# Earlier keys and values in a cross attention, latent products from the keys in place, and a last collecting by pairs of tiles

## The chip, the cores and the metric

The kernel runs on one core of one Trainium2 chip. The metric is the device time of one execution in microseconds (us), the median of three runs. The engines of the core are PE (TensorE, matmuls), DVE (VectorE), ACT (ScalarE), POOL (GpSimd) and SP (SyncE, which issues most DMAs). Each runs its own list of instructions in order; they meet through semaphores.

## The reference

Two layers of a decoder with six residual blocks, each followed by a layernorm, on x of 4 batches of 512 tokens of 512 numbers, and a context of 64 rows of 128 numbers for each batch. What the change touches:

```python
# block 2, the first cross attention (16 heads of 32, 64 keys from ctx_512)
qp = q @ Wq.T
kv = latent_kv @ Wkv_expand.T
k, v = jnp.split(kv, 2, axis=-1)
scores = jnp.einsum('bhqd,bhkd->bhqk', qh, kh) * inv_sqrt_d      # then causal
attn = jax.nn.softmax(scores, axis=-1)
out = jnp.einsum('bhqk,bhkd->bhqd', attn, vh)                    # then @ Wout.T

# block 5, the latent cross attention (kv_r: the 64 context rows with rope)
ctx_c = jnp.einsum('bhsl,bld->bhsd', attn, kv_r)
ctx_lat = jnp.einsum('bhsd,hkd->bhsk', ctx_c, w_kc_kv)           # then @ Wo.T

# block 6, eight experts of which each token takes two, and the last layernorm
out = jnp.zeros_like(hs).at[token_slots].add(out_rows * scores_sorted[:, None])
x = _layernorm(x + out, axis=-1)
```

## The kernel before

Nearly every matmul of the reference is computed as three: both operands are split into a high and a low half-precision part (names ending in _hi and _lo), and `mm3` (lines 119 to 121) adds high by high, high by low and low by high into one bank of PSUM. ACT makes a high part from PSUM, and DVE the low part as the difference, after ACT. The residual `resid` stays in SBUF, as 16 tiles of 128 tokens, four to a batch. All orders are written out by hand: one function for each engine and stage. The first and last batches of a stage are written out apart, with the middle ones in a loop.

**Stage B, the first cross attention** (`tensor_b`, `scalar_b`, `vector_b`). For each batch PE makes keys and values (`keys_values`, banks 4 and 5), queries (`query`, banks 2 and 3), scores of four tiles (`scores`, banks 4 and 5 for even tiles, 6 and 7 for odd ones), transposes of the softmax (`turned`, line 621), products with the values (`values`, banks 2 and 3) and the output (`out`, which stands in the next batch's turn). The queries of batch b+1 are made inside batch b; its keys and values at the end of batch b, after `values(b)`. On ACT, `keys_values` is four instructions of the keys (`kbd_hi`, line 704) and two of the values (`vbd_hi`, line 708); on DVE four (`kbd_lo`, line 804) and two (`vbd_lo`, line 809), which all wait for all six of ACT. The batch b+1 starts on PE with `scores`, after all six of DVE. In batches 1 to 3 ACT and DVE also turn the weights of the next stage into ternary ones, two chunks in the middle and two at the end: ACT `shift` (line 729), DVE `cut` (line 840), ACT `ternary` (line 736). At the end of a batch DVE also takes the statistics of the tiles of the batch before (line 140).

**Stage Z, the end of the latent attention** (in `tensor_e`, `scalar_e`, `vector_e`). `em_hi`, `em_lo` hold, for each head, the product of the value and output weights. For each batch b, PE multiplies it with the 64 rows of kv_r, for eight pairs of heads (line 1934, four banks in turn), ACT and DVE split the result into `ez_hi` (line 2039) and `ez_lo` (line 2182), and PE multiplies that with the attention (`ept`) for four tiles. The 64 rows of one batch are copied first from `kvr_hi` and `kvr_lo`: ACT copies `kb_hi` (line 2035), DVE `kb_lo` (line 2179), and PE waits for both before the batch and for all eight `ez_lo` before the first of its tiles. The copy `kb_lo` of a batch stands on DVE behind the residual addition and the statistics of the last tile of the batch before.

**Stage F, the experts.** 46 tiles of 128 gathered rows pass through PE. POOL scatters their results by DMA to `ybuf` in HBM. At the end, after the last scatter has landed, SP brings the rows of batches 2 and 3 back with four DMAs of 1 MB (`back`, line 2367: for each batch one of the first choice of each token and one of the second). For each tile, ACT scales the first rows (`first`, line 2601), POOL adds them to the residual (`add`, line 2681), and DVE adds the scaled second rows and takes statistics (`total`, lines 2841, 140 to 143). ACT takes the roots of a batch's variances (`deviations`, line 2605), DVE inverts them (`shift`, lines 2849 and 2850), ACT normalises four tiles (`final`, line 2610), and SP stores the batch (`store`, line 2378, 1 MB).

## Time and profile before

| | |
|---|---|
| median of 3 runs | 2155.91 us (2155.83 to 2156.37) |
| the profiled execution, its own time | 2152.35 us |
| its span in the profile | 2150.6 us |
| PE busy | 1877.8 us, 87% of the span |
| DVE busy | 1463.8 us, 68% |
| ACT busy | 812.8 us, 38% |
| POOL busy | 627.3 us, 29% |
| stage B (first key product of batch 0 to the first matmul of stage C) | about 240 to 493 us |
| stage Z | 1754.5 to 1879.5 us |
| last collecting, from the last scatter's landing | 2111.0 us to the end |

Times are from the start of the span. The profile follows one execution; the 1.75 us between its own time and its span lie outside the recorded instructions. Busy shares are means over stages that have different limits: the rows below are from the three stretches that the change touches.

### The profile page before, as it was taken

The numbers are of one execution on the slowest core, as the hardware profiler recorded it, in microseconds if no ns is written. First come the engines' busy times: TensorE is split into PE (matmuls) and PEld (weight loads), VectorE is DVE, ScalarE is ACT, GpSimd is POOL, SyncE is SP. The second block draws the span as 40 slices with busy tenths as digits, with TensorE's granted clock in tenths as the row PEclk, the third lists the DMA queues.
The fourth block names the chain that finished last, engine by engine and source line by source line (L and its number), as shares of the span: only waits on it lengthen the run. The fifth ranks groups of instructions, "written<-read, shape, count | busy, mean of one in ns | idle before, by whom it ended". The sixth has DMA issues, their size and how long they took to land.

```text
span 2150.6 us, 31748 instructions
## 1 busy us (share of the span) xinstructions
PE 1877.8 (87%) x11190; PEld 940.1 (44%) x11190; DVE 1463.8 (68%) x2387; ACT 812.8 (38%) x1249; POOL 627.3 (29%) x434
## 2 busy tenths in 40 slices
PE   7999576659989999689998899999999978999991
PEld 3444343334434444355555444444444434455550
DVE  5567776677885343567575699999999965634453
ACT  3334335452222332355454332222222243254463
POOL 2200000007997002233131033333333301144552
PEclk9999898979999999999999999999999989999996
DMA  7322001212443000020001000000000032333344
GB/s 286 118 78 78 6 8 71 78 64 76 152 172 118 1 1 3 22 70 18 21 18 32 27 19 25 19 24 20 23 24 18 24 111 84 144 117 107 129 148 148
DMA packets 52722, 145.26 MB, mean 68 GB/s; under 512 B 8826, under 2 KB 15738, under 8 KB 48384
## 3 DMA queue, kind: packets, MB, share of 16 engines
q1 hardware_dynamic: 45248, 123.26, 16.6%
q0 software_dynamic: 7360, 20.46, 3.0%
q8 instruction: 74, 1.21, 0.2%
q14 instruction: 40, 0.33, 0.1%
HBM read 108.03 MB, written 33.03 MB: 66 GB/s over the span
## 4 chain that ended last, share of the span: by engine, by line
PE 50%; issue 23%; DVE 14%; POOL 6%; ACT 5%; DMA 1%; POOLq 0%; DVEq 0%; ACTq 0%; SPq 0%
PE banks L119 9%; PE banks L120 9%; PE banks L121 9%; POOL e_p L1773 6%; PE banks L951 4%; PE banks L949 4%; PE banks L1409 3%; PE banks L961 2%; PE banks L963 2%; DVE resid L151 2%; DVE d_nmax L1564 1%; PE banks L1306 1%; DVE ch_lo L1039 1%; DVE bn_raw L140 1%; PE banks L1375 1%
## 5 line engine op out<-in xcount | busy, mean ns | idle before, releaser
L1773 POOL TENSOR_TENSOR e_p<-e_p,e_t 128x512 f32<-128x512 f32 x128 | 161.5, 1273 | 326.9 <-DVE e_t L2098 326.3
L949 PE MATMUL banks<-xT_hi,wc 128*128 128x512 f16 x512 | 195.1, 381 | 2.9 <-DVE c_hid L1034 1.9
L951 PE MATMUL banks<-xT_lo,wc 128*128 128x512 f16 x512 | 195.1, 381 | 0.0
L2090 DVE TENSOR_TENSOR e_p<-banks,e_cos 128x512 f32<-128x512 f32 x192 | 131.2, 683 | 13.7 <-PE banks L121 13.7
L2098 DVE TENSOR_TENSOR e_t<-banks,e_sin 128x512 f32<-128x512 f32 x192 | 131.1, 683 | 0.0
L505 POOL TENSOR_SCALAR raw<-raw 128x2048 f32<-128x2048 f32 (+2 forms) x8 | 26.8, 3350 | 316.8 <-DMA raw<-wd 279.1
L1564 DVE TENSOR_REDUCE d_nmax<-banks 128x1 f32<-128x384 f32 (+1 forms) x192 | 88.6, 502 | 42.2 <-PE banks L1377 42.1
L1034 DVE SCALAR_TENSOR_TENSOR c_hid<-banks,tern,c_silu 128x512 f32<-128x512 f32 x64 | 47.8, 746 | 98.3 <-PE banks L951 94.7
L1039 DVE TENSOR_TENSOR ch_lo<-c_hid,ch_hi 128x512 f16<-128x512 f32 x64 | 83.1, 1299 | 43.8 <-ACT ch_hi L1005 43.8
L1504 ACT ACTIVATE d_prob<-banks 128x512 f32<-128x512 f32 x160 | 93.8, 602 | 42.5 <-PE banks L1391 40.6
L1970 ACT ACTIVATE eq_hi<-banks 128x512 f16<-128x512 f32 x64 | 38.1, 597 | 174.8 <-PE banks L121 174.8
L961 PE MATMUL banks<-wc,ch_hi 128*128 128x512 f16 x256 | 97.1, 379 | 5.8 <-DVE ch_lo L1039 3.5
L1839 PE MATMUL banks<-e_p,e_g 128*64 128x512 f32 x384 | 92.0, 614 | 10.0 <-DVE kr_lo L2060 5.5
L119 PE MATMUL banks<-eq_hi,ew 128*128 128x512 f16 x256 | 97.3, 380 | 1.0 <-DVE resid L1585 1.0
L119 PE MATMUL banks<-xT_hi,ew 128*128 128x512 f16 x256 | 97.0, 379 | 0.0
L121 PE MATMUL banks<-xT_hi,ew 128*128 128x512 f16 x256 | 97.0, 379 | 0.0
L121 PE MATMUL banks<-eq_hi,ew 128*128 128x512 f16 x256 | 97.0, 379 | 0.0
L120 PE MATMUL banks<-xT_lo,ew 128*128 128x512 f16 x256 | 97.0, 379 | 0.0
L120 PE MATMUL banks<-eq_lo,ew 128*128 128x512 f16 x256 | 97.0, 379 | 0.0
L963 PE MATMUL banks<-wc,ch_lo 128*128 128x512 f16 x256 | 97.0, 379 | 0.0
L1005 ACT CAST ch_hi<-c_hid 128x512 f16<-128x512 f32 x64 | 39.5, 617 | 144.4 <-DVE c_hid L1034 144.4
L1375 PE MATMUL banks<-d_ks,d_qs 128*128 128x512 f16 (+3 forms) x256 | 70.0, 315 | 21.4 <-DVE d_nmax L1564 12.9
(387 smaller groups left out, 5052.9 us busy)
## 6 DMA issues: line engine op xcount, KB each, us to landing
raw<-wc SPq DMA_DIRECT2D x24, 1024.0 KB, 4.8
...
```

The lines of the kernel that those rows point to most:

```text
L119: nc.tensor.matmul(out, w_hi, x_hi, start=start, stop=False)
L120: nc.tensor.matmul(out, w_hi, x_lo, start=False, stop=False)
L121: return nc.tensor.matmul(out, w_lo, x_hi, start=False, stop=stop)
L949: nc.tensor.matmul(banks[:, w, :], wc[:, KC * w + k, bass.ts(e, P)], xT_hi[:, k, bass.ts(b, S)], start=k == 0, stop=False)
L951: last = nc.tensor.matmul(banks[:, w, :], wc[:, KC * w + k, bass.ts(e, P)], xT_lo[:, k, bass.ts(b, S)], start=False, stop=k == KC - 1)
L961: nc.tensor.matmul(banks[:, 4 + t, :], ch_hi[:, n % 2, bass.ts(t, P)], wc[:, 8 + e // 4, bass.ts(e % 4, D)], start=e == 0, stop=False)
L963: last = nc.tensor.matmul(banks[:, 4 + t, :], ch_lo[:, n % 2, bass.ts(t, P)], wc[:, 8 + e // 4, bass.ts(e % 4, D)], start=False, stop=e == ...
L1039: nc.vector.tensor_tensor(ch_lo[:, n % 2, :], c_hid[:, n % 2, :], ch_hi[:, n % 2, :], ALU.subtract)\
L1564: last = nc.vector.tensor_reduce(d_nmax[:, t, pair + a:pair + a + 1], bank[:, first:first + (t + 1) * P], AX.X, ALU.max, negate=True)
L1773: nc.gpsimd.tensor_tensor(e_p[:, a, c, :], e_p[:, a, c, :], e_t2[:, c, :], ALU.add)\
L2090: nc.vector.tensor_tensor(e_p[:, a, c, :], banks[:, c, :], e_cos[:, c, :], ALU.mult).then_inc(e_rot, 1)
L2098: nc.vector.tensor_tensor(e_t2[:, c, :], banks[:, QC - c, :], e_sin[:, QC - 1 - c, :], ALU.mult)\
```

## The change

It has three parts.

In stage B, PE makes keys and values of batch b+1 in the middle of batch b, between `query(b + 1, 1)` and `turned(b, 2)`, once DVE has read the scores of tile 2 out of banks 4 and 5. `keys_values` of ACT and DVE is cut in two: `keys` stands right behind `high(3)` and `low(3)`, ahead of the splits of the attention output (`bo_hi`, `bo_lo`), and `vals` behind them, where both stood. The keys' low parts wait for the four high parts of the keys alone.

In stage Z, PE reads `kvr_hi[:, b, :]` and `kvr_lo[:, b, :]` themselves; the copies and the two waits for them are gone. The wait for all eight `ez_lo` becomes eight waits, one ahead of each pair's products in the first tile of a batch.

In the last collecting, SP issues eight DMAs of 512 KB, two for each pair of tiles, each with a semaphore of its own; `first` and `total` wait for their pair's. `shift(2)` on DVE comes after the total of tile 12 rather than of tile 15. The last two tiles are normalised by DVE and not by ACT, and the last batch is stored with two DMAs of 512 KB.

```diff
                 if not final:
                     query(b + 1, 0)
                     query(b + 1, 1)
+                    pe.wait_ge(b_cent, ST * b + 3)
+                    keys_values(b + 1)
...
                 values(b)
-                if not final:
-                    pe.wait_ge(b_cent, ST * (b + 1))
-                    keys_values(b + 1)
...
         def scalar_b(act):
-            def keys_values(b):
+            def keys(b):
                 act.wait_ge(b_kv, b + 1)
                 act.nop()
                 for i in range(4):
                     r = slice(HD * i, HD * i + HD)
                     nc.scalar.mul(kbd_hi[r, :, i, :], banks[r, 4, 0:256].rearrange("p (m l) -> p m l", m=KC), 1 / WS)\
                         .then_inc(b_kvhi, 1)
+
+            def vals(b):
                 for a in range(2):
                     r = slice(64 * a, 64 * a + 64)
                     nc.scalar.mul(vbd_hi[r, :, a, :], banks[r, 5, :].rearrange("p (c a d) -> p c a d", a=2, d=HD)[:, :, a, :],
...
                     scalar_high(act, 1, 2, 2)
                     scalar_high(act, 1, 3, 3)
...
                 high(3)
+                if not final:
+                    keys(b + 1)
...
                 if not final:
-                    keys_values(b + 1)
+                    vals(b + 1)
...
-            def keys_values(b):
+            def keys(b):
                 for i in range(4):
                     r = slice(HD * i, HD * i + HD)
-                    vec.wait_ge(b_kvhi, 6 * (b + 1))
+                    vec.wait_ge(b_kvhi, 6 * b + 4)
                     nc.vector.scalar_tensor_tensor(
                         out=kbd_lo[r, :, i, :], in0=banks[r, 4, 0:256].rearrange("p (m l) -> p m l", m=KC), scalar=1 / WS,
                         in1=kbd_hi[r, :, i, :], op0=ALU.mult, op1=ALU.subtract).then_inc(b_kvlo, 1)
+
+            def vals(b):
                 for a in range(2):
                     r = slice(64 * a, 64 * a + 64)
+                    vec.wait_ge(b_kvhi, 6 * (b + 1))
                     nc.vector.scalar_tensor_tensor(
                         out=vbd_lo[r, :, a, :], in0=banks[r, 5, :].rearrange("p (c a d) -> p c a d", a=2, d=HD)[:, :, a, :],
...
                 low(3)
+                if not final:
+                    keys(b + 1)
                 for m in range(KC):
                     vec.wait_ge(b_ohi, KC * b + m + 1)
                     nc.vector.tensor_tensor(bo_lo[:, m, :], banks[:, 2 + m % 2, :], bo_hi[:, m, :], ALU.subtract)\
                         .then_inc(b_olo, 1)
                 if not final:
-                    keys_values(b + 1)
+                    vals(b + 1)
                 if not first:
                     cut(2)
...
             for b in range(B):
-                pe.wait_ge(e_kbhi, b + 2)
-                pe.wait_ge(e_kblo, b + 2)
                 for hp in range(PAIRS):
                     n = PAIRS * b + hp
                     if n >= 4:
                         pe.wait_ge(e_zlo, n - 3)
-                    for w, x, start, stop in ((kb_hi, em_hi, True, False), (kb_hi, em_lo, False, False),
-                                              (kb_lo, em_hi, False, True)):
+                    for w, x, start, stop in ((kvr_hi, em_hi, True, False), (kvr_hi, em_lo, False, False),
+                                              (kvr_lo, em_hi, False, True)):
                         for a in range(2):
-                            last = nc.tensor.matmul(banks[64 * a:64 * a + 64, Z_BANKS[hp % 4], :], w[:, :], x[:, 2 * hp + a, :],
+                            last = nc.tensor.matmul(banks[64 * a:64 * a + 64, Z_BANKS[hp % 4], :], w[:, b, :], x[:, 2 * hp + a, :],
                                                     start=start, stop=stop)
                     last.then_inc(e_z, 1)
                 if b >= 2:
                     tensor_logits(pe, ST * (b - 1) - 1)
-                pe.wait_ge(e_zlo, PAIRS * (b + 1))
                 for t in range(ST):
                     n = ST * b + t
                     if n >= 2:
                         pe.wait_ge(e_added, ST + n - 1)
                     for hp in range(PAIRS):
+                        if t == 0:
+                            pe.wait_ge(e_zlo, PAIRS * b + hp + 1)
                         x = bass.ts(t, P)
                         last = mm3(pe, banks[:, Z_OUT[t % 2], :], ept[:, b, 0, hp, x], ept[:, b, 1, hp, x], ez_hi[:, hp, :],
                                    ez_lo[:, hp, :], hp == 0, hp == PAIRS - 1)
...
                     act.wait_ge(e_m, h + 1)
                     nc.scalar.mul(em_hi[:, h, :], banks[:, j, :], 1 / WS).then_inc(e_mhi, 1)
             for b in range(B):
...
-                nc.scalar.copy(kb_hi[:, :], kvr_hi[:, b, :]).then_inc(e_kbhi, 1)
...
-                nc.vector.tensor_scalar(kb_lo[:, :], kvr_lo[:, b, :], 1.0, None, ALU.mult).then_inc(e_kblo, 1)
...
+        y_second = [Again(e_in[0].sem, 16 * 12), Again(e_in[1].sem, 16 * 12)]
+        pair_in = [[Again(y_in[2], 0), Again(y_in[3], 0)],
+                   [Again(d_stack[0], 12 * 16 * 2 * B), Again(d_stack[1], 12 * 16 * 2 * B)],
+                   [Again(e_in[2].sem, e_in[2].past(16 * 12)), Again(e_in[3].sem, e_in[3].past(16 * 12))],
+                   [Again(e_gp, PAIRS * B), Again(e_gd, PAIRS * B)]]
...
+            def back_pair(pair):
+                tile = HT + 2 * pair
+                b, t = tile // ST, tile % ST
+                for i in range(2):
+                    first = i * HTOK + 2 * pair * P
+                    sp.dma_start(f_back[b][:, i, t:t + 2, :], ybuf[1][first:first + 2 * P, :].rearrange("(t p) d -> p t d", p=P))\
+                        .then_inc(pair_in[pair][i].sem, 16)
 
...
             scattered(ALL)
-            back(2)
-            back(3)
+            for pair in range(HT // 2):
+                back_pair(pair)
             store(2)
-            store(3)
-            sp.wait_ge(stored, 16 * B)
+            sp.wait_ge(g_final, ST * B - 2)
+            sp.wait_ge(f_shifted, B + 2)
+            for tile in (NT - 4, NT - 2):
+                sp.dma_start(out[:, tile:tile + 2, :], resid[:, tile:tile + 2, :]).then_inc(stored, 16)
+            sp.wait_ge(stored, 16 * (B + 1))
 
...
                 b = tile // ST
                 act.wait_ge(g_take.sem, g_take.past(b // 2 + 1))
-                act.wait_ge(y_in[b], 16)
+                if b < 2:
+                    act.wait_ge(y_in[b], 16)
+                else:
+                    loaded = pair_in[(tile - HT) // 2][0]
+                    act.wait_ge(loaded.sem, loaded.past(16))
                 rows = f_back[b][:, 0, tile % ST, :]
                 nc.scalar.activation(rows, rows, ACT.Identity, scale=f_take[:, 0, tile:tile + 1]).then_inc(g_first.sem, 1)
...
                 deviations(b)
-                for tile in range(ST * b, ST * (b + 1)):
+                for tile in range(ST * b, ST * (b + 1) if b < B - 1 else NT - 2):
                     final(tile)
...
-                vec.wait_ge(y_second[b].sem, y_second[b].past(16))
+                loaded = y_second[b] if b < 2 else pair_in[(tile - HT) // 2][1]
+                vec.wait_ge(loaded.sem, loaded.past(16))
...
             for b in range(2, B):
                 for tile in range(ST * b, ST * (b + 1)):
                     total(tile)
-                if b == B - 1:
-                    shift(2)
+                    if tile == ST * (B - 1):
+                        shift(2)
             shift(3)
+            for tile in range(NT - 2, NT):
+                nc.vector.tensor_scalar(resid[:, tile, :], resid[:, tile, :], ln_stat[:, tile, 0:1], ln_inv[:, tile:tile + 1],
+                                        ALU.subtract, ALU.mult).then_inc(f_shifted, 1)
```

ACT at the end of a batch of the loop of stage B (the cast of `pt_hi` is `high(3)`, `raw` is `shift`, `bo_hi` the split of the attention output, `wc` is `ternary`), before:

```order
L722 CAST pt_hi<-banks 128x8x128
L727 ISA
L729 ACTIVATE raw_60<-raw_60,cols,tern 128x2048
L727 ISA
L729 ACTIVATE raw_61<-raw_61,cols,tern 128x2048
L773 CAST bo_hi<-banks 128x512 x4
L704 ACTIVATE kbd_hi<-banks 32x4x64 x4
L708 ACTIVATE vbd_hi<-banks 64x8x32 x2
L736 ISA
L736 ACTIVATE wc<-raw_60,cols 128x2048
```

and changed:

```order
L723 CAST pt_hi<-banks 128x8x128
L703 ACTIVATE kbd_hi<-banks 32x4x64 x4
L728 ISA
L730 ACTIVATE raw_60<-raw_60,cols,tern 128x2048
L728 ISA
L730 ACTIVATE raw_61<-raw_61,cols,tern 128x2048
L776 CAST bo_hi<-banks 128x512 x4
L709 ACTIVATE vbd_hi<-banks 64x8x32 x2
L737 ISA
L737 ACTIVATE wc<-raw_60,cols 128x2048
```

The four instructions of the keys have moved ahead of the two shifts and the four casts; the two of the values have stayed.

PE in stage Z at the start of a batch, the instructions that wait (`em` times the context rows, then the first pairs of the first tile), before:

```order
L1934 MATMUL banks<-em_hi,kb_hi 64x512 [waits e_zlo,e_kblo,e_kbhi]
L1934 MATMUL banks<-em_hi,kb_hi 64x512
L1934 MATMUL banks<-em_lo,kb_hi 64x512 x2
L1934 MATMUL banks<-em_hi,kb_lo 64x512 x2
L1934 MATMUL banks<-em_hi,kb_hi 64x512 [waits e_zlo]
```

and changed:

```order
L1940 MATMUL banks<-em_hi,kvr_hi 64x512 [waits e_zlo]
L1940 MATMUL banks<-em_hi,kvr_hi 64x512
L1940 MATMUL banks<-em_lo,kvr_hi 64x512 x2
L1940 MATMUL banks<-em_hi,kvr_lo 64x512 x2
L1940 MATMUL banks<-em_hi,kvr_hi 64x512 [waits e_zlo]
```

The waits for the copies are gone, the wait for `ez_lo` (that a bank is free) has stayed.

DVE at the very end of the program (`f_back` is what was brought back, `ln_inv` and `f_shift` are the inverse deviations and the shifts of a batch), before:

```order
L2841 SCALAR_TENSOR_TENSOR resid<-f_back_215,f_take,resid 128x512
L140 BN_STATS bn_raw<-resid 128x6
L142 BN_AGGR bn_mv<-bn_raw 128x2
L143 TENSOR_SCALAR ln_stat<-bn_mv 128x2
L2849 RECIPROCAL ln_inv<-ln_dev 128x4
L2850 SCALAR_TENSOR_TENSOR f_shift<-ln_stat,ln_inv 128x4
L2849 RECIPROCAL ln_inv<-ln_dev 128x4
L2850 SCALAR_TENSOR_TENSOR f_shift<-ln_stat,ln_inv 128x4
```

and changed:

```order
L2866 SCALAR_TENSOR_TENSOR resid<-f_back_213,f_take,resid 128x512
L140 BN_STATS bn_raw<-resid 128x6
L142 BN_AGGR bn_mv<-bn_raw 128x2
L143 TENSOR_SCALAR ln_stat<-bn_mv 128x2
L2874 RECIPROCAL ln_inv<-ln_dev 128x4
L2875 SCALAR_TENSOR_TENSOR f_shift<-ln_stat,ln_inv 128x4
L2905 TENSOR_SCALAR resid<-resid,ln_stat,ln_inv 128x512 x2
```

The inversion for batch 2 has moved ahead of the totals of tiles 13 to 15, and two normalisations have come behind the last one.

## Rows read from the trace of the kernel before

**Rows 1.** The page, chain that ended last: shares of the span by engine

```profile
PE 50%; issue 23%; DVE 14%; POOL 6%; ACT 5%; DMA 1%; POOLq 0%; DVEq 0%; ACTq 0%; SPq 0%
```

**Rows 2.** Timeline, batch 0 to 1: start, us, engine, line, operation [idle before <-releaser]

```profile
291.00 1.34 DVE L882 TENSOR_TENSOR bo_lo<-banks,bo_hi 128x512 f16<-128x512 f32 x2 [1.65 <-ACT bo_hi L773]
...
294.38 1.57 ACT L704 ACTIVATE kbd_hi<-banks 32x256 f16<-32x256 f32 x4 [0.50 <-PE banks L121]
295.98 0.78 ACT L708 ACTIVATE vbd_hi<-banks 64x256 f16<-64x256 f32 x2
...
296.79 1.77 DVE L804 SCALAR_TENSOR_TENSOR kbd_lo<-banks,kbd_hi 32x256 f16<-32x256 f32 x4 [2.19 <-ACT vbd_hi L708]
...
299.61 0.39 PE L119 MATMUL banks<-kbd_hi,bq_hi 128*128 128x256 f16 x1 [5.26 <-DVE vbd_lo L809]
...
302.47 1.22 DVE L563 TENSOR_TENSOR b_sm<-banks,causal 128x1024 f32<-128x1024 f32 x1 [3.00 <-PE banks L121]
```

**Rows 3.** Timeline, end of batch 1 to batch 2, ACT and DVE

```profile
342.69 4.08 ACT L729 ACTIVATE raw<-raw,cols,tern 128x2048 f32<-128x2048 f32 x2
...
347.27 1.29 DVE L882 TENSOR_TENSOR bo_lo<-banks,bo_hi 128x512 f16<-128x512 f32 x2 [3.22 <-ACT bo_hi L773]
...
355.77 2.36 DVE L840 TENSOR_SCALAR raw<-raw 128x2048 f32<-128x2048 f32 x2
...
363.58 1.23 DVE L563 TENSOR_TENSOR b_sm<-banks,causal 128x1024 f32<-128x1024 f32 x1 [0.55 <-issue]
```

**Rows 4.** Timeline, PE: transposes of tile 2 after an idle time, and a value product

```profile
279.90 1.09 PE L621 MATMUL banks<-ident,b_sm 128*128 128x128 f32 x8 [3.06 <-DVE b_sm L571]
...
332.66 1.97 PE L621 MATMUL banks<-ident,b_sm 128*128 128x128 f32 x8 [4.94 <-DVE b_sm L571]
...
350.24 0.38 PE L121 MATMUL banks<-wkv_hi,ctx_lo 128*128 128x512 f16 x1
```

**Rows 5.** Busy time by stretch, PE alone: stretch, us, busy (count), granted clock, DMA

```profile
329.80:333.20 3.40, 0.54 (x3) 0.50 0.00 0
```

**Rows 6.** Waits of PE, 1754 to 1880 us: line <- releaser, total, times, longest

```profile
PE banks L1934 <- issue: 5.5, 3, 2.6
PE banks L119 <- DVE ez_lo L2182: 2.8, 2, 1.4
PE banks L1934 <- DVE kb_lo L2179: 1.6, 1, 1.6
```

**Rows 7.** Timeline, stage Z, batch 1

```profile
1784.72 0.41 PE L1934 MATMUL banks<-em_hi,kb_hi 128*64 128x512 f16 x2 [2.57 <-issue]
...
1791.50 0.39 PE L119 MATMUL banks<-ez_hi,ept 128*128 128x512 f16 x1 [1.40 <-DVE ez_lo L2182]
...
1786.27 5.17 DVE L2182 TENSOR_TENSOR ez_lo<-banks,ez_hi 128x512 f16<-128x512 f32 x8 [1.65 <-ACT ez_hi L2039]
```

**Rows 8.** Timeline, the last collecting

```profile
2111.01 2.68 SPq L2367 DMA_DIRECT2D f_back<-ybuf  x4
...
2116.74 2.56 ACT L2601 ACTIVATE f_back<-f_back,f_take 128x512 f32<-128x512 f32 x4 [8.76 <-DMA f_back<-ybuf]
...
2117.55 5.38 POOL L2681 TENSOR_TENSOR resid<-resid,f_back 128x512 f32<-128x512 f32 x4 [7.81 <-ACT f_back L2601]
...
2119.66 0.92 DVE L2841 SCALAR_TENSOR_TENSOR resid<-f_back,f_take,resid 128x512 f32<-128x512 f32 x1 [15.35 <-DMA f_back<-ybuf]
...
2122.86 0.74 DVE L2841 SCALAR_TENSOR_TENSOR resid<-f_back,f_take,resid 128x512 f32<-128x512 f32 x1
...
2134.76 0.75 DVE L2841 SCALAR_TENSOR_TENSOR resid<-f_back,f_take,resid 128x512 f32<-128x512 f32 x1
...
2136.71 0.75 DVE L2841 SCALAR_TENSOR_TENSOR resid<-f_back,f_take,resid 128x512 f32<-128x512 f32 x1
...
2142.96 2.93 ACT L2610 ACTIVATE resid<-resid,f_shift,ln_inv 128x512 f32<-128x512 f32 x4 [0.44 <-DVE f_shift L2850]
```

**Rows 9.** Busy time by stretch while the rows come back (last two columns: DMA share, GB/s)

```profile
2114.00:2116.00 2.00, 0.00 (x0) 0.00 (x0) 0.00 (x0) 0.00 (x0) 0.00 (x0) 0.50 1.03 388
```

9 lines of the change are left out of this document (4 added, 5 removed).

## The prediction

> **What bounds the kernel now.** I read the chain of waits by engine first, then the timelines of the three stretches that the change touches, engine by engine. The chain shares [rows 1] say that half of the path is PE at work and 14% is DVE; a change pays where PE stands still in front of something, or where DVE is the engine that never stops. The timelines show three such places.
>
> In stage B, at the turn from batch 0 to 1, the three engines work one after the other [rows 2]: ACT splits the keys only from 294.38, DVE waits 2.19 us for ACT's last split, and PE waits 5.26 us for DVE's last one. At the turn from 1 to 2 ACT's two weight shifts (4.08 us) stand ahead of the attention output, for which DVE waits 3.22 us; after the keys and values DVE goes from the cut at 355.77 to the next scores at 363.58 with 0.55 us of idle time before these [rows 3]. So DVE carries that stretch, and what lets its cut start earlier moves the rest.
>
> In stage Z, PE waits four times before the product with the context rows: 1.6 us once for `kb_lo`, and three times put down to issue, 5.5 us in all, the longest 2.6; and twice for all eight `ez_lo`, 2.8 us [rows 6]. The copy is the releaser of the longest too: DVE's idle time before `ez_lo` (1.65 us before 1786.27) starts at 1784.62, where its copy ended, and PE starts at 1784.72 [rows 7].
>
> In the last collecting nothing overlaps at first: the DMAs are issued at 2111.01, ACT starts at 2116.74, POOL at 2117.55, DVE at 2119.66, after 15.35 us idle [rows 8].
>
> **Stage B, step by step.** Of the wait between the last output split and the next scores, the change takes out PE's `keys_values` (ACT waits 0.50 us for it), four key splits on ACT (1.57) and four on DVE (1.77); the value splits stay [rows 2]. That is 3.84 us a turn. What it puts elsewhere: on PE, `keys_values` now stands where PE idled 4.94 us (3.06 in batch 0) before the transposes of tile 2 [rows 4]. It took about 1.2 us up to 350.62, where its last matmul of 0.38 us ends [rows 4], so that idle time hides it; behind it on PE only those transposes queue. Its wait for the centring of tile 2 has long been met, since the two queries stand between.
>
> Turn 0 to 1: the key splits fall into the time in which PE and ACT make the first output chunk. DVE idles 1.65 us there [rows 2] and gets 1.77 us of work that must also wait for ACT's 1.57; bounds of the cost 0.1 and 1.6, I take 0.5. Gain 3.3 us. DVE then also waits for PE's first scores, 2.86 us from 299.61 to 302.47 [rows 2], which are cold; with the idle time before them cut from 5.26 to about 2 they may run at the higher level and take half, 1.4 less. I count half of that, 0.7.
>
> Turns 1 to 2 and 2 to 3 (alike): ACT's 1.57 us of keys stand ahead of the shifts, and `bo_hi` behind these, so the output comes 1.6 us later: PE's second pair of value products and DVE's low parts wait for it. 3.84 less 1.57 is 2.27 us for each turn. PE's idle time before that second pair grows from about 2.3 to 3.9 us, which may drop its clock for it and cost up to 1.3 (six matmul pairs at twice their spacing); I take 0.4. Together 2 x 1.9 = 3.7.
>
> The clock: the transposes took 1.97 us after 4.94 us idle and 1.09 after 3.06 [rows 4], and the granted clock of the first stretch was 0.50, the lower level of 1.2 GHz [rows 5]. The idle time will be about 3.7, between the two. Bounds: no gain, or 0.9 on the transposes and about as much on the queries behind them in each of two batches, 3.6 in all. Without a row I count none.
>
> Stage B: 3.3 + 0.7 + 3.7 = 7.7 us, from 4 (clock lost, splits fully exposed) to 12.
>
> **Stage Z.** Batch 0: PE starts after `em_lo` instead of the copy, 0.15 us; and it no longer waits for the eighth `ez_lo` (1.40 us): the pairs are 5.17/8 = 0.65 us apart on DVE [rows 7] and three matmuls of PE take as long, so each is ready when its turn comes. 1.55. Batch 1: PE may start 2.57 us sooner, but its fifth pair needs the first `ez_lo`, and DVE has statistics to do until 1784.45. DVE then starts `ez_lo` at once, 1.8 us sooner than at 1786.27, and PE follows it by one pair: last pair done about 1787.8, and the tiles start there and not at 1791.50 [rows 7]: 3.7. Behind them POOL's low rows come about 0.2 late. 3.5. Batches 2 and 3: their share of the issue waits, 5.5 - 2.6 = 2.9 together [rows 6]; the wait for `ez_lo` is not there, since other work of PE stands between. Sum 1.55 + 3.5 + 2.9 = 8.0. Bounds 5 and 10 (in batch 1 only the 2.57; or a cold stretch that goes as well). Removing the copies from ACT and DVE themselves gives nothing else.
>
> **The last collecting.** The same bytes come in the same order, but in halves. The first rows of pair 0 are 512 KB; by the rate of 388 GB/s once it streams [rows 9] that is 1.4 us less than for 1 MB, so ACT starts at about 2115.1 and POOL at 2115.8. The second rows of pair 0 land when the first megabyte did, 2116.7 [rows 8]; DVE starts behind POOL's first addition (5.38/4 = 1.35 us), at 2117.2, not at 2119.66. POOL has 8 x 1.35 = 10.8 us and ends at 2126.6. While POOL works DVE's totals are 3.20 us apart (2119.66, 2122.86), alone 1.95 (2134.76, 2136.71) [rows 8]: four starts up to 2126.8, then 1.95 each and 0.4 for the moved `shift(2)`, and the last total starts at 2135.0 instead of 2136.71. From there the program before needs 2150.6 - 2136.71 = 13.9 us, with two times four normalisations in it (2.93 for four). Now batch 2's are done earlier (-2.9), DVE does two of the last four beside ACT (-1.5), `shift(2)` and a wait of about 0.6 us fall away, and a second store issue adds 0.4: 9.3. End at 2144.3, gain 6.3. Bounds: 2.5 if DVE's start does not move and only half of the normalisations is hidden, 8 if DVE's pace under POOL gets better. The eight issues are about 0.67 us each (four took 2.68 [rows 8]), 5.4 in all, and stay ahead of the data.
>
> The four issues of before stream: the DMA share was 1.03 two microseconds after the last of them [rows 9]. Against halving speaks the Trainium skill, "DMA: Bandwidth & Descriptors", section Bandwidth: it wants batches of 1 MiB or more for 75% of the peak. By that rule the last pair lands later and DVE waits for it; by the row the engines are full whatever the size of a piece.
>
> **Sum.** 7.7 + 8.0 + 6.3 = 22.0. Against the profiled execution, 2152.35 - 22.0 = 2130.3; the median of the runs stood 3.56 above that execution, so 2155.91 - 22.0 = 2133.9. The stages between are long runs of PE work that start when their forerunner ends, so I let every gain through to the end. About 0.2%, 4.3 us, is what a measurement of this kernel can tell from no change.
>
> **Rivals.** A, a warmer PE: the idle times shrink below what drops the clock, in stage B (3.6 more) and before the tiles in stage Z (1.7 more): 2128.6. For it: 3.06 us idle stayed warm; against: 3.7 is nearer to 4.94 than it looks. Chance 0.12.
>
> B, a late output split: in batches 1 and 2 `bo_hi` behind keys and shifts lets PE fall cold for values and scores, and the 2.27 us shrink to nothing; and DVE's idle time in batch 0 does not hold the keys (1.6). 22.0 - 3.7 - 1.1 - 0.7: 2139.4. For it: ACT is the engine for which DVE waited 3.22 us. Chance 0.17.
>
> C, small pieces: a half takes as long as a whole did (2119.66 - 2116.74 = 2.9 us), so the eighth lands at 2111 + 2.8 + 8 x 2.9 = 2137, its two totals, normalisations and store end at 2148.4, and the tail gives 2.2: 2138.0. Chance 0.07.
>
> D, swallowed: a transfer that is not in the chain before holds a later stage, so B's and Z's gains end there: 2155.9 - 6.3 = 2149.6. Nothing in the waits of PE names one. Chance 0.04.
>
> E, slower: the halves don't stream at all, each waits for the one before. The first took 5.7 us from issue to ACT's start; eight of these end at 2156.6, and with 11.2 us behind the last the end is 2167.8, 17.2 later than before, against 15.7 won: 2157.4. It decides from 5.5 us a piece. The DMA share of 1.03 [rows 9] speaks against it. Chance 0.02.
>
> **Chances.** My forecast has 0.58 (2130 to 2138). The range of 8 in 10 reaches over A and B and C: 2128 to 2141. Faster by over 0.2% is all but half of D, E and a remainder: 0.95; within 0.2% 0.03; slower 0.02.
>
> **What would show it.** In the profile of the changed kernel: PE's wait for `vbd_lo` gone from 5.26 to about 2.6; `kbd_lo` ahead of `bo_lo`; `bo_lo` 4.8 us after `low(3)` in batches 1 and 2; the granted clock at the transposes of tile 2. In stage Z no wait on a copy, one of about 0.5 us for `ez_lo` inside batch 1. At the end ACT starts 4.1 us after the first issue, totals 3.2 us apart until POOL is done, then 1.95. The forecast is wrong if the tail is longer than 35 us from the first issue, or if stage C does not start about 7 us sooner.

## The result, and the profile after

| | kernel before | changed kernel |
|---|---|---|
| median | 2155.87 us (4 runs, 2151.47 to 2156.37) | 2127.55 us (4 runs, 2125.17 to 2133.39) |
| ratio | | 0.9875 [0.9856, 0.9894] |
| the profiled execution, its own time | 2152.35 us | 2126.96 us |
| its span | 2150.6 us | 2125.2 us |

By the ratio the change made the kernel faster by 1.25%, 27 us (23 to 31). A second timing on another chip gave 0.9877 [0.9862, 0.9893]. The prediction's 2133.9 us stands for a gain of 22.0; the median came 6.4 us below it and half a microsecond below the low end of the range, the second timing (2128.4 us) just inside.

The page of the changed kernel, busy time of PE and the shares of the chain that ended last [rows 1]:

```profile
PE 1882.2 (89%) x11190; PEld 939.9 (44%) x11190; DVE 1462.4 (69%) x2385; ACT 810.8 (38%) x1243; POOL 626.8 (29%) x434
...
PE 51%; issue 22%; DVE 14%; POOL 6%; ACT 4%; DMA 1%; POOLq 0%; DVEq 0%; SPq 0%; ACTq 0%
```

The shares hardly move: no part changed what bounds the kernel, three stretches only became shorter. They have to be looked up one by one.

**Stage B.** Timeline of ACT, DVE and PE at the turn from batch 0 to 1, which answers to [rows 2]:

```profile
286.65 1.57 ACT L703 ACTIVATE kbd_hi<-banks 32x256 f16<-32x256 f32 x4
...
288.25 1.77 DVE L808 SCALAR_TENSOR_TENSOR kbd_lo<-banks,kbd_hi 32x256 f16<-32x256 f32 x4 [0.24 <-ACT kbd_hi L703]
290.24 0.69 DVE L891 TENSOR_TENSOR bo_lo<-banks,bo_hi 128x512 f16<-128x512 f32 x1 [0.22 <-ACT bo_hi L776]
...
294.46 0.88 DVE L816 SCALAR_TENSOR_TENSOR vbd_lo<-banks,vbd_hi 64x256 f16<-64x256 f32 x2
295.47 0.39 PE L119 MATMUL banks<-kbd_hi,bq_hi 128*128 128x256 f16 x1 [2.36 <-DVE vbd_lo L816]
...
298.33 1.23 DVE L563 TENSOR_TENSOR b_sm<-banks,causal 128x1024 f32<-128x1024 f32 x1 [3.00 <-PE banks L121]
```

`kbd_lo` stands ahead of `bo_lo`, and PE's wait for the last split fell from 5.26 to 2.36 us. DVE's own wait for the scores behind it is 3.00 us as before: the scores still ran at PE's lower clock. Now the turn from 1 to 2 [rows 3], with two rows of PE [rows 4]:

```profile
328.53 1.34 PE L621 MATMUL banks<-ident,b_sm 128*128 128x128 f32 x8 [3.94 <-DVE b_sm L571]
...
338.30 1.57 ACT L703 ACTIVATE kbd_hi<-banks 32x256 f16<-32x256 f32 x4
339.89 4.08 ACT L730 ACTIVATE raw<-raw,cols,tern 128x2048 f32<-128x2048 f32 x2
...
339.81 0.65 PE L119 MATMUL banks<-pt_hi,vbd_hi 128*64 128x512 f16 x2 [2.45 <-DVE pt_lo L842]
...
344.61 1.29 DVE L891 TENSOR_TENSOR bo_lo<-banks,bo_hi 128x512 f16<-128x512 f32 x2 [2.94 <-ACT bo_hi L776]
...
349.51 2.36 DVE L847 TENSOR_SCALAR raw<-raw 128x2048 f32<-128x2048 f32 x2
...
357.31 1.23 DVE L563 TENSOR_TENSOR b_sm<-banks,causal 128x1024 f32<-128x1024 f32 x1 [0.55 <-issue]
```

DVE still waits 2.94 us for `bo_hi`, behind keys and shifts on ACT, and the first value products take 0.65 us a pair, not 0.41 as at the full clock (2.4 GHz): they ran at a granted clock of 0.50, the lower level of 1.2 GHz. Below, "cold" stands for this level.

**Stage Z.** All waits of PE from 1744 to 1870 us, to be read against [rows 6], and the timeline of batches 0 and 1 [rows 7]:

```profile
PE banks L2459 <- ACT fxT L2582: 3.4, 2, 1.8
PE banks L2492 <- DVE xgT L2829: 1.7, 1, 1.7
PE banks L1940 <- DVE em_lo L2182: 1.4, 1, 1.4
PE banks L2492 <- DMA xg<-xrows,f_from: 1.2, 1, 1.2
PE banks L119 <- issue: 0.5, 1, 0.5
PE banks L1940 <- DVE ez_lo L2187: 0.3, 1, 0.3
```

```profile
1744.87 0.41 PE L1940 MATMUL banks<-em_hi,kvr_hi 128*64 128x512 f16 x2 [1.41 <-DVE em_lo L2182]
...
1770.99 0.41 PE L1940 MATMUL banks<-em_hi,kvr_hi 128*64 128x512 f16 x2
1774.10 0.41 PE L1940 MATMUL banks<-em_hi,kvr_hi 128*64 128x512 f16 x2 [0.32 <-DVE ez_lo L2187]
...
1776.81 0.39 PE L119 MATMUL banks<-ez_hi,ept 128*128 128x512 f16 x1
```

Of 9.9 us of waits on copies, issue and `ez_lo`, 0.3 are left in the batches. (The 0.5 put down to issue comes behind them, ahead of the experts.)

**The last collecting** [rows 8]:

```profile
2091.88 4.44 SPq L2384 DMA_DIRECT2D f_back<-ybuf  x8
2096.07 1.33 ACT L2625 ACTIVATE f_back<-f_back,f_take 128x512 f32<-128x512 f32 x2 [7.09 <-DMA f_back<-ybuf]
2096.88 2.48 POOL L2705 TENSOR_TENSOR resid<-resid,f_back 128x512 f32<-128x512 f32 x2 [6.14 <-ACT f_back L2625]
2098.17 1.74 DVE L2866 SCALAR_TENSOR_TENSOR resid<-f_back,f_take,resid 128x512 f32<-128x512 f32 x1 [12.85 <-POOL resid L2705]
...
2116.23 0.75 DVE L2866 SCALAR_TENSOR_TENSOR resid<-f_back,f_take,resid 128x512 f32<-128x512 f32 x1
...
2118.92 1.00 DVE L2905 TENSOR_SCALAR resid<-resid,ln_stat,ln_inv 128x512 f32<-128x512 f32 x2
2119.04 1.52 ACT L2634 ACTIVATE resid<-resid,f_shift,ln_inv 128x512 f32<-128x512 f32 x2 [0.44 <-DVE f_shift L2875]
2120.59 0.89 SPq L2434 DMA_DIRECT2D out<-resid  x2
```

DVE starts 6.3 us after the first issue (8.65 before), and ACT and DVE normalise the last four tiles side by side. From the first issue to the end: 33.3 us, 39.6 before.

### The profile page after: what moved, and what is told of

Read it like the earlier page. It is cut to its first block, busy times and chain, and to the rows that moved or that the text cites. A ratio compares the mean times of both kernels' runs of the same rounds, so it can differ in the third digit from the quotient of the medians.

```text
span 2125.2 us, 31744 instructions
## 1 busy us (share of the span) xinstructions
PE 1882.2 (89%) x11190; PEld 939.9 (44%) x11190; DVE 1462.4 (69%) x2385; ACT 810.8 (38%) x1243; POOL 626.8 (29%) x434
## 4 chain that ended last, share of the span: by engine, by line
PE 51%; issue 22%; DVE 14%; POOL 6%; ACT 4%; DMA 1%; POOLq 0%; DVEq 0%; SPq 0%; ACTq 0%
PE banks L119 9%; PE banks L121 9%; PE banks L120 9%; POOL e_p L1781 6%; PE banks L961 4%; PE banks L959 4%; PE banks L1419 3%; PE banks L971 2%; PE banks L973 2%; DVE resid L151 1%; DVE d_nmax L1574 1%; DVE ch_lo L1049 1%; DVE bn_raw L140 1%; PE banks L1316 1%; PE banks L2492 1%
## 5 line engine op out<-in xcount | busy, mean ns | idle before, releaser
L1847 PE MATMUL banks<-e_p,e_g 128*64 128x512 f32 x384 | 92.0, 614 | 10.1 <-DVE kr_lo L2066 5.5
```

## Experiments

Executions of one kernel differ by up to 11 us (the kernel before took 2147.83 to 2158.98 on one or the other chip), about as much as one part of the change is worth. So each run was read twice: by its time, and by the lengths of stretches in its profile. The stretches, in us, from the starts of the same instructions in each trace; behind a stroke, how much of the stretch had a granted clock of 0.50:

| profile | start to batch 0's first scores | those to stage C | stage C to stage Z | stage Z to the experts | last loads to the end |
|---|---|---|---|---|---|
| before | 255.9 | 232.6 / 68 | 1266.0 / 48 | 129.6 / 4.6 | 39.6 |
| e2_only_z | 255.6 | 232.2 / 68 | 1263.8 / 44 | 119.4 / 0 | 39.4 |
| e3_only_f | 255.7 | 234.7 / 82 | 1267.6 / 55 | 131.3 / 7.7 | 33.5 |
| changed kernel | 254.1 | 228.1 / 85 | 1262.6 / 44 | 119.8 / 0 | 33.3 |
| e1_only_b | 255.3 | 227.9 / 92 | 1267.5 / 58 | 127.7 / 0.7 | 39.3 |
| e5_after_again | 255.1 | 228.3 / 96 | 1263.5 / 48 | 119.8 / 0 | 33.2 |
| e6_z_wait_all | 254.7 | 226.3 / 79 | 1269.3 / 55 | 122.7 / 0.8 | 33.8 |
| e7_f_whole | 254.6 | 224.4 / 79 | 1263.9 / 44 | 119.8 / 0 | 35.0 |
| v1_shift_late | 255.2 | 218.5 / 65 | 1263.0 / 51 | 119.8 / 0 | 33.1 |
| v2_early_scores | 255.6 | 214.9 / 65 | 1266.9 / 55 | 119.8 / 0 | 33.3 |
| v3_stats_low1 | 254.8 | 209.7 / 65 | 1268.4 / 58 | 119.8 / 0 | 33.8 |
| e8_filler | 255.7 | 220.3 / 41 | 1258.4 / 34 | 119.8 / 0 | 33.4 |
| v4_filler | 254.1 | 201.5 / 41 | 1258.8 / 38 | 119.8 / 0 | 33.2 |

In the fourth column all thirteen rows are one and the same program. In the first eight it moves by 6.7 us from profile to profile, over all by 10.9, without anything being changed there. Its length goes with the time at 0.50: 34 and 38 us in the two shortest, 44 to 58 in the others, and on the mean 0.4 us of length for each of these microseconds. The first three rows have the old stage B, the next five the changed one. The experts, between the last two columns, took 226.9 to 227.4 us in every profile.

**One part alone.** Three kernels, each the kernel before with one of the parts of the diff: the hunks of stage B, those of stage Z, those of the last collecting.

> The kernel before with the stage B part of the change alone. Theory 1 (the profile of the changed kernel read stage by stage): the part is worth 5.6 us in stage B, so 5 to 6.5 faster than the kernel before. Theory 2 (the prediction's term): 7.7. Theory 3 (the extra 1.8 us ahead of stage B's first scores and 2.2 us between 1653 and 1754 us are also made by this part, through PE's clock): 9 to 10. In the profile: batch 3's first scores on DVE (before 424.78) minus batch 0's (before 255.88, in the same profile) is 164.6 in the changed kernel against 168.9, a difference of 4.3; the span ahead of batch 0's first scores differs by under 0.3 from before if the part has nothing to do with it, and by 1.8 if it has.

> The kernel before with the stage Z part alone. Theory 1 (read from the changed kernel's profile): 9.8 us, of which 1.7 to 2 is the cold stretch (granted clock 0.50, 1824.9 to 1828.3 in before) that goes as well; so 9 to 10.5 faster. Theory 2 (prediction): 8.0, the cold stretch stays. Theory 3 (part of the 9.8 came because the stage began at another moment): under 8 here. In the profile: first f_w matmul minus the span at which stage Z's first product starts shrinks by 9.8 by theory 1 and there is no stretch at 0.50 in stage Z.

> The kernel before with the last collecting changed alone. Theory 1 and the prediction agree: 6.3 us, from the issue of the loads (39.6 us to the end in before) to the end 33.3. Rival (the tail gained partly because the work ahead ended otherwise): 4 to 5. Everything up to the last collecting is the program before, so the span at batch 0's first scores (255.88 in before, 254.10 in the changed kernel) and at the first product of stage Z (1754.48) show how far one and the same program moves from one profiled execution to the next: 0 to 0.3 us if it doesn't, 1 to 2 us if the 1.8 and 2.2 us were chance.

| | median (same 14 runs of before: 2156.19) | ratio |
|---|---|---|
| e1_only_b | 2144.03 | 0.9945 [0.9928, 0.9961] |
| e2_only_z | 2143.63 | 0.9945 [0.9928, 0.9961] |
| e3_only_f | 2148.60 | 0.9966 [0.9954, 0.9978] |

By their times the parts are worth 11.9 (8 to 15), 11.9 (8 to 15) and 7.3 us (5 to 10). The intervals hold theory 1 of e2 and of e3. For e1 the interval holds the 9 to 10 of theory 3 alone; theory 1's 5 to 6.5 and theory 2's 7.7 lie below it.

e1: by its profile the batches took 45.09, 58.91 and 61.51 us between their first scores (before: 46.59, 61.11, 61.20; changed kernel: 44.23, 58.98, 61.40): 3.4 together, near theory 1's 4.3; the third turn gained nothing. The start is 0.5 shorter, not 1.8, and the stretch from stage C to Z 1.4 longer, where theory 3 had it 2.2 shorter. So theory 1 holds for the stage, and theory 3, which the time favours, fails the signs that it named in the profile. By its time the kernel gained 8 to 15 us, the stage as a whole 4.7 (232.6 to 227.9): what the rest is stays open.

e3's profile gives its last part 33.5 us, 6.1 less than before. It also shows how far one program moves: stage Z began 3.4 us later than in the kernel before, though nothing ahead of it is changed.

e2 took 119.4 us in stage Z, 10.1 less than before and with nothing at 0.50, as its theory 1 says. e2 and e3 together with e1 settle the stage. PE's busy time and granted clock (last but two) from its first product to the experts, in e1, in the kernel before, in e3 and in e5; the first three are the same program there:

```profile
1751.00:1878.00 127.00, 112.60 (x778) 1.00 0.31 113
```

```profile
1754.00:1884.00 130.00, 114.97 (x778) 0.98 0.30 109
```

```profile
1758.00:1889.00 131.00, 116.39 (x778) 0.97 0.30 109
```

```profile
1747.00:1866.00 119.00, 112.44 (x777) 1.00 0.32 120
```

With no, one and two stretches at the lower level the old stage took 127.7, 129.6 and 131.3 us: 1.8 a stretch. (A further stretch at 0.50 begins in the last 0.7 to 1.2 us of each of the three, behind the batches.) The new one stayed at the full level in the batches of every one of its profiles, and took 119.4 to 119.8 (122.7 with the wait of e6 put back). So its own work is worth 127.7 - 119.7 = 8.0, and the clock adds 0 to 3.6, 1.9 in the profile of before.

**The changed kernel again.**

> The changed kernel unaltered, timed again beside the others and profiled a second time. Theory 1 (the change's own work is worth 5 in stage B, 8.0 in stage Z and 6.1 in the last collecting, the rest is PE's clock): Z's first product to the first product of the selected experts takes 119.5 to 120 us again with no stretch at 0.50, the tail 33.1 to 33.5, batch 0's first scores to stage C 228 to 229; between stages D and Z the time may differ from the first profile by up to 5 us, as it did among kernels that are the same program there (891.9 to 895.6). Rival (the time between the stages is set by the kernel): it is 891.8 again within 0.3.

2128.40 us (4 runs, 2124.28 to 2129.51; 9 of before 2153.20). Theory 1 holds in its stages, 119.8, 33.2 and 228.3, but the time from the start of stage C's last product to stage Z was 891.4, 0.4 from the first profile, which is nearly what the rival says. The other profiles decide against the rival: 891.9 in e7 and 897.3 in e6, programs that are alike there. Batch 2 took 60.05 us here and 61.40 in the first profile: one program, 1.35 apart.

**Stage Z: wait for all eight again.** The changed kernel with

```diff
+                pe.wait_ge(e_zlo, PAIRS * (b + 1))
                 for t in range(ST):
...
-                        if t == 0:
-                            pe.wait_ge(e_zlo, PAIRS * b + hp + 1)
```

> The changed kernel, with the copies gone, but PE waiting for all eight ez_lo before the first tile of a batch as in the kernel before. Batch lengths in stage Z were 30.24, 31.81, 34.17 in the kernel before and 26.12, 29.35, 30.94 in the changed one. Theory 1 (the terms of the prediction): the copies alone give 2.57, 1.47 and 1.47 at the starts of batches 1, 2 and 3; the wait per pair gives 1.40 in batch 0 and about 1.1 in batch 1; so 27.5, 30.4, 30.9 here, Z to the selected experts 122.2. Rival (the wait for all eight only moves to the tiles that follow): 26.1, 29.4, 30.9 as in the changed kernel, 119.8.

Batches of 27.60, 30.79 and 30.94 us, 122.7 to the experts; one execution, 2135.53 us. The two waits are back in the timeline of PE, the tiles of batches 0 and 1:

```profile
1757.07 0.39 PE L119 MATMUL banks<-ez_hi,ept 128*128 128x512 f16 x1 [1.41 <-DVE ez_lo L2186]
...
1785.18 0.39 PE L119 MATMUL banks<-ez_hi,ept 128*128 128x512 f16 x1 [1.41 <-DVE ez_lo L2186]
```

Theory 1 holds, with 1.45 us in batch 1 where it had 1.1: of the 8.0 us, 2.9 are the wait per pair and 5.1 the copies.

**The last collecting: whole megabytes.** The changed kernel with the loads as before, `for pair in range(0, HT // 2, 2)` and `f_back[b][:, i, :, :]` for two pairs; the rest of the end stays.

> The changed kernel, with the rows of the last two batches loaded in four pieces of 1 MB as before and not eight of 512 KB; the end (last two tiles normalised on DVE, two stores, shift(2) one tile earlier) stays changed. The tail from the first issue was 39.6 in before, 33.3 in the changed kernel. Theory 1 (the prediction's parts): the halves gave 1.7 of it (the last total starts that much sooner), the new end 4.6; tail 35.0 here. Rival A (the halves gave nothing, DVE's pace under POOL sets the totals): 33.3. Rival B (the halves gave most): 37 or more.

35.0 us from the first issue to the end; one execution, 2126.97 us. ACT, and DVE's first total:

```profile
2096.00 2.56 ACT L2625 ACTIVATE f_back<-f_back,f_take 128x512 f32<-128x512 f32 x4 [8.92 <-DMA f_back<-ybuf]
...
2098.78 1.07 DVE L2866 SCALAR_TENSOR_TENSOR resid<-f_back,f_take,resid 128x512 f32<-128x512 f32 x1 [15.37 <-DMA f_back<-ybuf]
2101.47 2.56 ACT L2625 ACTIVATE f_back<-f_back,f_take 128x512 f32<-128x512 f32 x4 [2.91 <-DMA f_back<-ybuf]
```

First issue 2090.14, DVE's first total 8.64 us behind it; with halves it was 6.29. Theory 1 holds: the halves gave 1.7 to 1.8, the new end the rest, 4.3 to 4.5. What a smaller piece costs can be read here too. ACT's starts on the first rows are 5.47 us apart for 2 MB in whole pieces, 383 GB/s; in the changed kernel (2096.07, 2098.80, 2102.03, 2104.70) 8.63 us for 3 MB in halves, 364 GB/s. Read in the same way, the four profiles with whole pieces give 374 to 389 GB/s (mean 384) and the nine with halves 350 to 383 (mean 365): about 5% on the mean, though the ranges meet.

**Shifts behind the outputs.** A version that goes on from the changed kernel:

```diff
                 if not final:
                     keys(b + 1)
-                if not first:
-                    shift(2)
-                    shift(3)
                 for m in range(KC):
...
                 if not final:
                     vals(b + 1)
                 if not first:
+                    shift(2)
+                    shift(3)
                     ternary(2)
```

and on DVE the four `stats(b - 1, t)` ahead of `cut(2)`, `cut(3)`.

> The changed kernel with one thing more: on ACT the two weight shifts of batches 1 to 3 (4.08 us) stand behind the output and value splits, and on DVE the four statistics stand ahead of the two cuts that need the shifts. If ACT's shifts are what DVE waits 2.94 us for ahead of bo_lo (theory 1: DVE is the path at the turn), the turns 1 to 2 and 2 to 3 take as long from kbd_lo to the end of vbd_lo as turn 0 to 1, 7.1 us and not 9.6, and the end of batch 3 wins 2.9: 2.5 + 2.5 + 2.9 = 7.9 us faster than the changed kernel, about 2119.7. Rival (PE's cold products decide, or the later cut and ternary hold the next batch): 0 to 4 us. Rival on the other side: the raw weights come free about 4 us later and their loads reach stage C late: slower by 1 to 4.

2122.83 us, 0.9856 [0.9839, 0.9874] of before. Turns 43.83, 53.47 and 57.90. DVE at the turn from 1 to 2:

```profile
338.90 1.77 DVE L807 SCALAR_TENSOR_TENSOR kbd_lo<-banks,kbd_hi 32x256 f16<-32x256 f32 x4 [0.24 <-ACT kbd_hi L703]
340.70 1.29 DVE L890 TENSOR_TENSOR bo_lo<-banks,bo_hi 128x512 f16<-128x512 f32 x2
342.96 1.34 DVE L890 TENSOR_TENSOR bo_lo<-banks,bo_hi 128x512 f16<-128x512 f32 x2 [0.97 <-ACT bo_hi L773]
344.29 0.88 DVE L815 SCALAR_TENSOR_TENSOR vbd_lo<-banks,vbd_hi 64x256 f16<-64x256 f32 x2
```

From the start of `kbd_lo` to the end of `vbd_lo` 6.3 us, not 9.6: the 2.94 us of waiting ahead of the first `bo_lo` are gone. The stage is 8.5 us shorter than the mean of the five profiles with the changed order (227.0), theory 1 said 7.9; stage C to Z took 1263.0, so no load came late. ACT's shifts were what held the turns, as the prediction's rival B had it for part of its price. That the two sums agree is in part luck. Against the same five profiles, turn 1 to 2 won 5.5 us and not 2.5, with only 3 us of it at 0.50 where they had 13 to 21; turn 2 to 3 won the 2.5; the end of batch 3, where 2.9 were expected, won nothing (63.26 against a mean of 63.17), though DVE's first wait for `bo_hi` there fell from 3.22 to 2.30 us.

**Scores that wait for the keys alone, and statistics in DVE's idle time.**

```diff
-                mm3(pe, banks[:, 5, :], ctx2_hi...
+                mm3(pe, banks[:, 7, :], ctx2_hi...
...
-                pe.wait_ge(b_kvlo, 6 * (b + 1))
+                pe.wait_ge(b_kvlo, 6 * b + 4)
                 pe.wait_ge(b_qlo, KC * (b + 1))
                 scores(b, 0)
+                pe.wait_ge(b_kvlo, 6 * (b + 1))
                 scores(b, 1)
```

with three `stats(b - 1, t)` moved ahead of `low(0)`.

> v1 with two things more. First: the values product of the next batch goes to bank 7 instead of 5 (PE waits for the centring of tile 3 before keys_values), so that the scores of its first tile, in banks 4 and 5, wait for the four key splits alone and not for the value splits. Second: on DVE three of the four statistics of the batch before stand ahead of low(0), where DVE idled 3.91 us for ACT's pt_hi, and not at the end of the batch. Theory 1 (DVE is the path from turn to turn): DVE's wait of 1.7 to 3.0 us for batch 1's first scores goes, and each of batches 1, 2 and 3 gets shorter by 3 x 1.23 = 3.7 us; against v1's 43.83, 53.47, 57.90 the turns are about 41.5, 50 and 54, and stage C starts 12 to 13 us sooner than in v1: about 2110. Rival 1: ACT's shifts, 4.08 us from the end of the value splits, are waited for by the cuts (DVE is there 3.7 us sooner now): 2.5 us a batch of the 3.7 comes back, total gain 5: 2118. Rival 2: with denser work DVE is no longer the path and the scores or PE's turning set the pace: 0 to 3 us.

2119.24 us, 0.9840 [0.9826, 0.9853]. The first part held: turn 0 to 1 took 40.00 us, and DVE no longer waited for batch 1's scores. The second part was a miss: batch 1 took 55.18 us, 1.7 longer than in v1. The idle time is not ahead of `low(0)` but of `low(1)`, and was 3.91 us as before; the statistics had held PE's turning of tile 1 up. Two instructions of DVE in batch 1:

```profile
323.09 1.23 DVE L842 TENSOR_TENSOR pt_lo<-banks,pt_hi 128x1024 f16<-128x1024 f32 x1 [3.91 <-ACT pt_hi L724]
...
349.51 1.23 DVE L847 TENSOR_SCALAR raw<-raw 128x2048 f32<-128x2048 f32 x1 [0.76 <-ACT raw L731]
```

One place further on, behind `centre(2)`:

> The v2 kernel with the three statistics in the idle time itself: behind centre(2) and ahead of low(1), and not ahead of low(0), where they held PE's turning of tile 1 up (batch 1's first scores to low(1): 27.5 us against 23.9 in v1). Theory (the idle 3.91 us of DVE ahead of low(1) is free, since ACT's second ternary and pt_hi end it): the turns 1 to 2 and 2 to 3 are 3.5 us shorter each than with v1, 50 and 54 us, minus nothing else; stage C starts at 459 to 462 instead of 470.5; 2109 to 2112. Rival (the cuts then wait for ACT's shifts, as v2 showed with 0.76 us): 1 to 2 us of it come back in each batch, 2113 to 2115.

2113.56 us, 0.9800 [0.9785, 0.9815]: turns 42.24, 52.32 and 53.99. (The first is one program with v2's 40.00: it had 17 us at 0.50, v2's 7.) The idle time ahead of `low(1)` is down to 0.25 us, and part of the gain came back where the rival said:

```profile
320.86 1.22 DVE L842 TENSOR_TENSOR pt_lo<-banks,pt_hi 128x1024 f16<-128x1024 f32 x1 [0.25 <-ACT pt_hi L724]
...
348.07 1.23 DVE L847 TENSOR_SCALAR raw<-raw 128x2048 f32<-128x2048 f32 x1 [0.77 <-ACT raw L731]
349.33 1.23 DVE L563 TENSOR_TENSOR b_sm<-banks,causal 128x1024 f32<-128x1024 f32 x1
```

**PE kept at work.** The table shows that the changed stage B has more time at 0.50 (79 to 96 us, mean 86) than the old one (68 to 82, mean 73), though it is shorter. To weigh that, matmuls without use were put where PE idles; they write a free bank.

```diff
+            def filler(count):
+                for i in range(count):
+                    nc.tensor.matmul(banks[:, 6, :], wkv_hi[:, 0, 0:P], wkv_hi[:, 1, :], start=True, stop=True)
...
             def values(b):
+                filler(7)
                 pe.wait_ge(b_ptlo, ST * (b + 1))
...
+                        if m == 2:
+                            filler(4)
                         pe.wait_ge(b_olo, KC * b + m - 1)
...
                     keys_values(b + 1)
+                    pe.wait_ge(b_cent, ST * (b + 1))
+                    filler(7)
```

> The changed kernel with matmuls that serve nothing but to keep PE at work where it idles in stage B: seven (128x128 on 128x512, 0.21 us apart at the full granted clock) ahead of the transposes of tile 2, seven ahead of the value products (idle 2.45 us), four ahead of the third of them. They write a bank that is free; the results are the same. In five profiles of programs with the changed stage B, batch 0's first scores to stage C took 224.4 to 228.3 us, with 78 to 96 us of it at the granted clock of 0.50; in three with the old stage B 232.1 to 234.7, with 68 to 82 us. Theory 1 (part of the stage B gain is eaten by the lower clock, which the new order brings on by leaving PE idle longer ahead of and between the value products): less than 60 us at 0.50, and 220 to 224 us, so 2 to 5 faster than the changed kernel. Rival (DVE is the path all the same and hides the cold products): fewer microseconds at 0.50, but 226 to 228 as in the changed kernel. Rival on the other side (the fillers run cold themselves, at 0.43 us each, and hold the products up by 1 to 1.5 us a place): 230 or more.

2120.63 us (5 runs, 2115.80 to 2126.58), 0.9837 [0.9817, 0.9858]. PE alone, granted clock over 254 to 480 us, in the kernel before, the changed one, and e8:

```profile
254.00:480.00 226.00, 141.02 (x775) 0.85 0.14 51
```

```profile
254.00:480.00 226.00, 153.32 (x792) 0.81 0.15 53
```

```profile
254.00:480.00 226.00, 157.86 (x894) 0.91 0.16 56
```

Theory 1 holds: 41 us at 0.50 and 220.3 us for the stage, 6.7 below the mean of the changed order. PE's cold work is on the path in stage B. One idle time outlived it, 3.18 us ahead of the second half of the value products, where ACT's shifts hold up `bo_hi`. In batch 1 the products behind it ran cold, in batch 2 at the full level:

```profile
342.70 0.64 PE L119 MATMUL banks<-pt_hi,vbd_hi 128*64 128x512 f16 x2 [3.18 <-DVE bo_lo L900]
...
401.86 0.41 PE L119 MATMUL banks<-pt_hi,vbd_hi 128*64 128x512 f16 x2 [3.18 <-DVE bo_lo L900]
```

So the length of the idle time just ahead does not settle by itself at which level the work behind it runs.

The two together, v3 with four, seven and four fillers:

> v3 with the filling matmuls of e8 (four, seven and four). Theory 1: as in e8, another 2 to 5 us. Rival: DVE carries the batches of v3 without a break, PE's clock is then of no weight, and the time is that of v3 within 1 us; or, where the fillers are cold, longer.

2102.73 us (5 runs, 2096.67 to 2105.96), 0.9758 [0.9743, 0.9772], turns 40.44, 50.65 and 52.65. The rival falls, and theory 1's 2 to 5 us were too few: it is 10.8 faster than v3. In the two profiles stage B is 8.2 shorter, and the unchanged stretch from stage C to Z 9.6, with 38 us of it at 0.50 against 58. This version beats both kernels, by 2.4% and 1.2%. Both kernels with fillers had the two shortest times from stage C to Z of all (1258.4 and 1258.8) and the least time at 0.50 in it. Why PE is colder or warmer there from profile to profile was not tried.

## Why the prediction was right, and where it was off

The sum over mean stretches: 1.0 us ahead of batch 0 (three profiles of the old order against five of the changed one), 6.1 in stage B, 0.4 in the unchanged stages, 9.8 in stage Z, 6.1 in the last collecting, together 23.4. The timed ratio says 27 (23 to 31). The 3 to 4 us between them are within the interval and stay unexplained.

The forecast of 22.0 is near the 23.4, but in part by luck: stage B fell short by 1.6 us, stage Z came out 1.8 above, and the clock had a hand in both; 1.4 came from stretches that the sum had at nothing. Rival A's 2128.6 is the forecast nearest to the median, but the 3.6 us that it had in stage B did not come, and the 1.7 in stage Z did. Of the two signs for a wrong forecast, the tail (33.3 against 35) is clear, and stage C began 6.2 us sooner in the pair of profiles, 7.1 on the mean, where about 7 was named.

The pair of single profiles differs by 25.4, mainly because in it the unchanged stages happened to fall out 3.4 us apart.

**Stage B: 7.7 forecast, 6.1 measured.** The mechanism was right: `kbd_lo` ahead of `bo_lo`, PE's wait down to 2.36 (2.6 named), `bo_lo` 4.9 us behind the end of `low(3)` in batch 1 (4.8 named). Turn 0 to 1: from `low(3)`'s start to the end of `vbd_lo` 11.34 us before, 8.56 after, a gain of 2.8 where 3.3 stood. In part that is PE again: batch 0's value products took 0.58 and 0.71 us a pair, 0.41 before. The 0.7 us for warmer scores was the term that failed: they ran cold and DVE waited 3.00 us again. The turn as a whole won 2.9 on the mean, where 4.0 stood. Turn 1 to 2, five profiles against three: 1.9, as forecast. Turn 2 to 3: 0.85 instead of 1.9. (The end of batch 3, not in the sum, won 0.5.) In turn 2 to 3 the clock term was too small: 0.4 was taken with a bound of 1.3. In the first profile the value products of batch 2 ran at the lower level in both halves, where 0.41 a pair was the duration at the full one,

```profile
400.75 0.54 PE L119 MATMUL banks<-pt_hi,vbd_hi 128*64 128x512 f16 x2 [2.45 <-DVE pt_lo L842]
...
406.30 0.65 PE L119 MATMUL banks<-pt_hi,vbd_hi 128*64 128x512 f16 x2 [2.88 <-DVE bo_lo L891]
```

and e8 shows that such cold work costs time: this turn took 57.45 us there, 60.4 on the mean of the five. One of the five, e7, took 58.97 with 20 us at 0.50 against 27 in the first profile. The idle time ahead of the second half, which was to grow from 2.3 to 3.9 us, was 2.88 here; it was 4.06 in batch 1 of e6 and of e7, where the first half ran at the full level, and most of the second half then ran cold. Rival A, a warmer PE by shorter idle times, was the wrong way round here: 3.94 us idle ahead of the transposes of tile 2 gave 1.34, between the 1.09 and 1.97 of [rows 4], but the stage as a whole got colder.

**A step that was not in the sum.** In batch 0 too, ahead of the first scores, DVE's key splits wait for the four of ACT's keys and no longer for the values: `kbd_lo` starts 1.68 us behind ACT's first split and not 2.49, 0.8 earlier. In the two first profiles PE's queries waited for the low part behind these splits, 1.12 us before and 0.31 after:

```profile
247.51 0.39 PE L119 MATMUL banks<-xT_hi,wb_hi 128*128 128x512 f16 x1 [1.12 <-DVE bq_lo L815]
```

```profile
245.74 0.39 PE L119 MATMUL banks<-xT_hi,wb_hi 128*128 128x512 f16 x1 [0.31 <-DVE bq_lo L822]
```

So the 0.8 are on the path there. In e2, e3 and most of the later profiles PE was at 0.50 from the first key product or just behind it, the queries took longer and did not wait, and the 0.8 gave PE nothing. The first scores came 1.0 earlier on the mean of five profiles and 0.8 on that of all ten with these splits; how much of this is the splits is not shown. The wait `b_kvhi >= 6 * b + 4` was read for the turns alone.

**Stage Z: 8.0 forecast, 8.0 of own work, 9.8 in all.** From one first product to the next, before and after: 30.24 and 26.12; 31.81 and 29.35; 34.17 and 30.94; the last batch alike, 33.4. That is 4.1, 2.5 and 3.2. The first two are the forecast's 1.40 + 3.5 + 1.47 with 0.2 left over, since the wait of 2.57 at the start of batch 1 lies between them (the 0.15 for the first copy lies ahead of the first product). The third is 1.47 and the cold stretch. It was among the bounds and in rival A, with 1.7 us and a chance of 0.12 for the whole rival. In the nine profiles of the new stage, and in e6, it did not return in the batches: this half of rival A was right. But it was not there in e1 either, which has the old stage, so how much of it there is to win changes from profile to profile.

**The last collecting: 6.3 forecast, 6.1 to 6.3 measured,** by both of its terms (1.7 for the halves, 1.8 measured). DVE's totals under POOL came in pairs in the first profile, 4.02 and 1.94 us apart, a mean of 3.0, not evenly 3.2. Where POOL adds beside it one total took 1.74 us, the last one, alone, 0.75. The Trainium skill, "SBUF — State Buffer", section "SBUF: two separate sides", says that a VectorE instruction with two inputs in SBUF, as this one, and one of GpSimd lock the port pair that they share, and the later one blocks. By that rule some totals take longer while POOL adds and none does alone; the trace agrees (0.74 and 1.76 us for the second and third total, 0.74 to 0.75 for the last five).

Rival C is out. A half did not take as long as a whole: the pieces came at 364 GB/s against 383 (means of all profiles 365 and 384). The Trainium skill, "DMA: Bandwidth & Descriptors", section Bandwidth, asks for 1 MiB or more for 75% of the peak; in this queue, with eight pieces in flight one behind the other, 512 KB cost 5% on the mean, and in e3, at 383, nothing. D and E are out as well: the lead of 7.1 us with which stage C began, on the mean, is 7.5 at stage Z, and the halves stream.
